# Transformer block on eight cores: the first mixing's residual as an add on VectorE with its products in alternation, a GpSimd wait at the start, and the last norm's scale applied after its product

**Profile.** One profiled execution on the slowest core, in us unless ns is written; L12 is line 12 of the kernel. 1 busy time (PEld: TensorE's weight loads), 2 busy tenths in 40 slices (PEclk: granted clock), 3 DMA queues, 4 the chain that ended last, 5 costly groups with the idle time before them and its releaser, 6 DMA issues.

```text
span 175.9 us, 3833 instructions; the slowest of 8 cores (169.7 to 175.9 us)
## 1 busy us (share of the span) xinstructions
PE 165.2 (94%) x1380; PEld 137.8 (78%) x1380; DVE 133.3 (76%) x253; ACT 121.5 (69%) x250; POOL 79.7 (45%) x159
## 2 busy tenths in 40 slices
PE   7665999899999999999999999999999999999993
PEld 6444877689998898998867778878878788887872
DVE  2496975769999999871615879988988888975471
ACT  4235879573659579596764949999998998776210
POOL 3072160200496444143315857886677711951240
PEclk9997999998889988999999999999999999999999
DMA  5999910196437500700063000000000000000011
GB/s 155 288 224 310 347 67 6 48 408 259 121 121 238 209 30 4 238 0 0 0 242 107 14 1 1 5 5 3 5 3 5 1 1 7 6 3 0 4 59 60
DMA packets 4210, 15.85 MB, mean 90 GB/s; under 512 B 480, under 2 KB 1248, under 8 KB 2784
## 3 DMA queue, kind: packets, MB, share of 16 engines
q1 hardware_dynamic: 4192, 15.62, 26.9%
HBM read 15.02 MB, written 0.52 MB: 88 GB/s over the span
## 4 chain that ended last, share of the span: by engine, by line
PE 84%; DVE 5%; ACT 3%; DMA 3%; issue 1%; SPq 0%; DVEq 0%; ACTq 0%
PE banks L388 36%; PE banks L658 9%; PE banks L635 9%; PE banks L669 9%; PE banks L539 3%; PE banks L469 3%; DMA ct<-in_ctx 3%; PE banks L527 2%; PE banks L616 2%; PE banks L443 1%; DVE turns L952 1%; PE banks L627 1%; PE banks L450 1%; PE banks L430 1%; PE banks L457 1%
## 5 line engine op out<-in xcount | busy, mean ns | idle before, releaser
L1134 DVE TENSOR_REDUCE nmx<-banks 128x1 f32<-128x512 f32 x64 | 41.2, 684 | 6.5 <-PE banks L635 6.2
L888 ACT ACTIVATE wt<-banks 128x512 f32<-128x512 f32 x64 | 34.8, 597 | 4.8 <-PE banks L658 4.0
L635 PE MATMUL banks<-kst,qst 128*128 128x512 f32 x64 | 28.0, 442 | 0.0
L658 PE MATMUL banks<-qst,kst 128*128 128x256 f32 x128 | 25.9, 291 | 0.1
L658 PEld LDWEIGHTS banks<-qst,kst 128*128 128x128 f32 x128 | 20.9, 188 | 4.2 <-ACT wt L888 1.7
L669 PE MATMUL banks<-wt,va 128*17 128x128 f32 x512 | 17.1, 274 | 0.1
L1197 POOL TENSOR_TENSOR rstd<-veps,small_sb 128x1 f32<-128x1 f32 x8 | 4.7, 630 | 25.6 <-DVE veps L971 25.6
L669 PEld LDWEIGHTS banks<-wt,va 128*17 128x17 f32 x512 | 12.6, 97 | 2.6 <-issue 0.5
L801 ACT ACTIVATE gh<-banks,small_sb 128x256 fp32r<-128x256 f32 x16 | 6.8, 477 | 11.3 <-PE banks L388 8.1
L1218 POOL TENSOR_TENSOR kr<-kr,rbuf 128x512 f32<-128x512 f32 x4 | 8.0, 2011 | 14.2 <-DVE kr L1054 14.2
L635 PEld LDWEIGHTS banks<-kst,qst 128*128 128x128 f32 x64 | 12.0, 189 | 3.0 <-issue 2.7
(11 more groups left out here) (210 smaller groups left out, 432.7 us busy)
## 6 DMA issues: line engine op xcount, KB each, us to landing
w1r<-in_w SPq DMA_DIRECT2D x4, 1024.0 KB, 13.5
w2r<-in_w SPq DMA_DIRECT2D x4, 1024.0 KB, 7.0
wkv<-in_wkv SPq DMA_DIRECT2D x2, 512.0 KB, 7.9
w1r<-in_l_wq SPq DMA_DIRECT2D x1, 1024.0 KB, 5.3
w2r<-in_l_wout SPq DMA_DIRECT2D x1, 1024.0 KB, 4.8
w2r<-in_l_wt SPq DMA_DIRECT2D x1, 1024.0 KB, 4.7
ct<-in_ctx SPq DMA_DIRECT2D x2, 256.0 KB, 4.2
x<-in_x SPq DMA_DIRECT2D x1, 512.0 KB, 6.6
```

Of the source, the lines that this page charges most:

```text
L635: pe.matmul(wait_bank(pe, "M", (u, n)), qst[:, u % RING, n // 2, n % 2, :], kst[:, 2 * q + n // 2, :], start=True, stop=True).then_inc(fil ...
L658: mm = pe.matmul(bank[number % SCORE_BANKS][:, pr * 2 * P:(pr + 1) * 2 * P], kst[:, 2 * q + pr, cols(n)], qst[:, u % RING, pr].rearrange(" ...
L888: act.activation(wt[:, number % WT_RING, :], bank[number % SCORE_BANKS], ACT.Exp, scale=float(HD) ** -0.5).then_inc(exp_done, 1)
L1134: dve.tensor_reduce(nmx[:, u, n:n + 1], group(dve, "M", (u, n)), AX.X, ALU.max, negate=True).then_inc(emptied("M", (u, n)), 1)
```

**Timings so far.**

| | value |
|---|---|
| time, median of 3 runs | 177.92 us (176.87 to 178.83) |
| profiled execution, its own time | 177.73 us |
| its span on the slowest core (the eight: 169.7 to 175.9) | 175.9 us |
| PE busy / PEld / DVE / ACT / POOL | 165.2 / 137.8 / 133.3 / 121.5 / 79.7 us |
| mean granted TensorE clock, cores 0 to 7 | 0.982, 0.983, 0.983, 0.974, 0.976, 0.976, 0.976, 0.965 |

**Computes.**

```python
n1 = layernorm(x)                                         # eps 1e-5
energy = (ctx @ Wq.T + bq) @ (ctx @ Wk.T + bk).T          # 512 x 512
x = x + n1 @ softmax(energy).T                            # the first mixing
h = layernorm(x)
x = x + h + route(h) * (gelu(h @ w1 + b1) @ w2 + b2)      # route: sigmoid of the router's score
x = x + attention(layernorm(x) @ Wq1, rope, ctx @ Wkv) @ Wout + bout    # 32 heads of 16
scale = mean(abs(W)); t = clip(round(W / scale), -1, 1)
x = x + layernorm(x) @ (t * scale).T + bias               # the last, ternary product
```

**Change tried.**

- Start: GpSimd waits for the rotary angles (VectorE) before it splits wkv.
- First mixing: the two identity products are gone; VectorE adds x to the finished bank and stores it in x, the norm reads x, and ScalarE's two copies from the bank to x are gone. The eight leading products alternate between the tiles, the XM of tile 0 is closed after 16 products, and tile 0 is normalized ahead of the statistics of tile 1. One piece of w1's rest is made ahead of it on VectorE. The third key product is cut in two around the transposes of tile 1.
- Last norm of tile 1: VectorE only takes off the mean (scaled by D, in two halves) and TensorE transposes that. ScalarE sums its squares and takes the root; the reciprocal, with the ternary scale, is the factor in the last add. Six filler products (HOT) are gone, and the rests' ternary products are issued half by half of the output.
- GpSimd waits for the third norm of tile 0 ahead of one key stage.

```diff
@@ -92,8 +92,8 @@
           ("M", 2, 2), ("S", 4, 0), ("M", 2, 3)]
 STEPS = [e for u in range(UNITS) for e in attention_step(u)]
 STEPS += [("AV", UNITS - 1, 0), ("X4T", 0, 0), ("RO", -1, UNITS - 1), ("OP", 1, 1), ("T", 1, 2), ("OP", 1, 2), ("OP", 1, 3), ("X4R", 0, 0),
-          ("OA", 1, 0), ("LM", 1, 0), ("FF", 0, 0), ("FF", 0, 1), ("FO", 0, 0), ("LN", 3, 1), ("HOT", 2, 6), ("FO", 0, 1), ("X4T", 1, 0), ("X4T", 1, 1),
-          ("X4R", 1, 0), ("X4R", 1, 1), ("FF", 1, 0), ("FF", 1, 1), ("FO", 1, 0), ("FO", 1, 1)]
+          ("OA", 1, 0), ("CN", 1, 0), ("FF", 0, 0), ("FF", 0, 1), ("X4T", 1, 0), ("X4T", 1, 1), ("FO", 0, 0), ("SQ", 1, 0), ("X4R", 1, 0), ("X4R", 1, 1),
+          ("FF", 0, 2), ("FO", 0, 1), ("FF", 1, 0), ("FF", 1, 1), ("FF", 1, 2), ("SC", 1, 0), ("FO", 1, 0), ("FO", 1, 1)]
 ATTENTION
...
@@ -451,11 +457,6 @@
                     if i == CT - 1:
                         tr.then_inc(filled("AT", k), 1)
 
-            def residual(i, first):
-                pe.wait_ge(ld["x"], 16)
-                dst = wait_bank(pe, "XM", i) if first else bank[PLAN["XM", i][0]]
-                pe.matmul(dst, ident, x[:, i, :], start=first, stop=False)
-
             for i in range(CT - 1):
                 transpose_rows(i)
             transpose_tokens("XT", 0, 0)
@@ -466,32 +467,33 @@
 
                 for k in range(k0, k1):
                     done(k)
-                    mm = pe.matmul(bank[PLAN["XM", i][0]], x_[:, k, cols(i)], att_[:, k, :], start=(i == 0 and x_ is xth and att_ is atth and k == 0),
-                                   stop=(att_ is attl and k == CT - 1))
+                    mm = pe.matmul(bank[PLAN["XM", i][0]], x_[:, k, cols(i)], att_[:, k, :], start=(x_ is xth and att_ is atth and k == 0),
+                                   stop=(i == 0 and att_ is attl or i == 1 and x_ is xtl) and k == CT - 1)
                 return mm
 
-            residual(1, True)
-            wait_bank(pe, "XM", 0)
-            pe.wait_ge(xt_hi, 1)
-            mix(0, xth, atth, lambda k: pe.wait_ge(at_hi, k + 1), 0, 2)
-            residual(0, False)
-            mix(0, xth, atth, lambda k: pe.wait_ge(at_hi, k + 1), 2, CT)
+            for k in range(CT):
+                for i in range(T):
+                    if k == 0:
+                        wait_bank(pe, "XM", i)
+                        pe.wait_ge(xt_hi, i + 1)
+                    mix(i, xth, atth, lambda k: pe.wait_ge(at_hi, k + 1), k, k + 1)
             wait_read(pe, "XT", 0)
             mix(0, xtl, atth, lambda k: None)
-            pe.wait_ge(xt_hi, 2)
-            mix(1, xth, atth, lambda k: None)
             mix(0, xth, attl, lambda k: wait_read(pe, "AT", k)).then_inc(filled("XM", 0), 1)
+            mix(1, xth, attl, lambda k: None)
             wait_read(pe, "XT", 1)
-            mix(1, xtl, atth, lambda k: None)
-            mix(1, xth, attl, lambda k: None).then_inc(filled("XM", 1), 1)
+            mix(1, xtl, atth, lambda k: None).then_inc(filled("XM", 1), 1)
+
 
             pe.wait_ge(wkv_hi, 2)
             pe.wait_ge(wkv_lo, 2)
             keys_values("KP", 0, 0)
             transpose_tokens("X2T", 1, 0)
             keys_values("KP", 0, 1)
+            keys_values("KP", 0, 2, (0,), (0,))
             transpose_tokens("X2T", 1, 1)
-            keys_values("KP", 0, 2)
+            keys_values("KP", 0, 2, (0,), (1,))
+            keys_values("KP", 0, 2, (1,))
...
@@ -605,18 +607,21 @@
 
                 s = CHUNK_T % SLOTS
                 pe.wait_ge(t_done, KF)
-                for p, blocks in enumerate(X4_PARTS[i]):
-                    if part == 0:
+                if part == 0:
+                    for p, blocks in enumerate(X4_PARTS[i]):
                         pe.wait_ge(f_hi, sum(map(len, X4_PARTS[:i])) + p + 1)
-                    else:
+                        for half in range(2):
+                            dst = wait_bank(pe, "FF", (i, half)) if p == 0 else bank[PLAN["FF", (i, half)][0]]
+                            for k in blocks:
+                                pe.matmul(dst[:, 0:D // 2], fth[:, k, cols(i)], w2h[s][:, k, half * D // 2:(half + 1) * D // 2], start=(k == 0), stop=False)
+                else:
+                    half = part - 1
+                    for p, blocks in enumerate(X4_PARTS[i]):
                         wait_read(pe, "X4T", (i, p))
-                    for half in range(2):
-                        dst = wait_bank(pe, "FF", (i, half)) if (part, p) == (0, 0) else bank[PLAN["FF", (i, half)][0]]
                         for k in blocks:
-                            mm = pe.matmul(dst[:, 0:D // 2], (fth, ftl)[part][:, k, cols(i)], w2h[s][:, k, half * D // 2:(half + 1) * D // 2],
-                                           start=(part == 0 and k == 0), stop=(part == 1 and k == KF - 1))
-                        if part == 1 and k == KF - 1:
-                            mm.then_inc(filled("FF", (i, half)), 1)
+                            mm = pe.matmul(bank[PLAN["FF", (i, half)][0]][:, 0:D // 2], ftl[:, k, cols(i)],
+                                           w2h[s][:, k, half * D // 2:(half + 1) * D // 2], start=False, stop=(k == KF - 1))
+                    mm.then_inc(filled("FF", (i, half)), 1)
...
@@ -775,21 +776,15 @@
             round_tokens("XT", 0, xth, xt_hi)
             for k in range(CT):
                 act.activation(atth[:, k, :], group(act, "AT", k), ACT.Copy).then_inc(at_hi, 1)
-                if k == 1:
+                if k == 0:
                     round_tokens("XT", 1, xth, xt_hi)
             act.wait_ge(ld_w1[0], 16)
             for k in range(KF):
                 act.activation(w1h[0][:, k], w1r[0][:, k], ACT.Copy).then_inc(w1_first_hi, 1)
             w1_round(1)
             act.activation(warm[:, 2:3], minus_half, ACT.Gelu_apprx_tanh)
-            def read_back(i):
-                act.wait_ge(ln_xn, T + i + 1)
-                act.activation(x[:, i, :], bank[PLAN["XM", i][0]], ACT.Copy).then_inc(emptied("XM", i), 1)
-
-            read_back(0)
             round_tokens("X2T", 0, x2h, x2_hi)
             round_tokens("X2T", 1, x2h, x2_hi)
-            read_back(1)
 
             def gelu_pair(p):
                 c = p // 2
@@ -903,6 +898,13 @@
                     blocks = next(ks for t_, part, ks in T_PARTS if (t_, part) == (u, n))
                     src = group(act, "T", (u, n))[:, 0:len(blocks) * P].rearrange("p (k n) -> p k n", n=P)
                     act.activation(ath[:, blocks[0]:blocks[-1] + 1, cols(u)], src, ACT.Copy).then_inc(at2_hi, 1)
+                elif kind == "CN":
+                    act.activation(warm[:, 1:2], last_eps[:], ACT.Sqrt)
+                elif kind == "SQ":
+                    act.wait_ge(ln_xn, 3 * T + 3)
+                    act.activation(rbuf[:, 1, :], xn[:, u, :], ACT.Square, accum_out=last_squares[:]).then_inc(last_squared, 1)
+                    act.wait_ge(last_squared, 1)
+                    act.activation(last_root[:], last_squares[:], ACT.Sqrt, scale=1.0 / D ** 3, bias=last_eps[:]).then_inc(last_rooted, 1)
                 elif kind == "X4T":
                     rows = slice(X4_PARTS[u][n][0], X4_PARTS[u][n][-1] + 1)
                     src = group(act, "X4T", (u, n)).rearrange("p (k n) -> p k n", k=KF)[:, rows]
...
@@ -1017,11 +1020,9 @@
             for i in range(T):
                 ln_apply(0, i)
             rest_tokens("XT", 0, xtl, xth, xt_hi)
-            for k in range(2):
+            for k in range(CT):
                 att_rest(k)
             rest_tokens("XT", 1, xtl, xth, xt_hi)
-            for k in range(2, CT):
-                att_rest(k)
 
             def w1_rest(c):
                 dve.wait_ge(w1_his, c)
@@ -1035,11 +1036,18 @@
                 dve.wait_ge(w2_his, c + 1)
                 dve.tensor_tensor(w2l[c % SLOTS][:], w2r[c % SLOTS][:], f32(w2h[c % SLOTS][:]), ALU.subtract).then_inc(w2_los, 1)
 
-            for i in range(T):
-                ln_stats_of(1, i, group(dve, "XM", i))
-                ln_variance(1, i)
-            for i in range(T):
-                ln_apply(1, i, bank[PLAN["XM", i][0]])
+            def residual(i):
+                dve.tensor_tensor(x[:, i, :], group(dve, "XM", i), x[:, i, :], ALU.add).then_inc(emptied("XM", i), 1)
+
+            w1_first_rest(0)
+            residual(0)
+            wait_read(dve, "XM", 0)
+            ln_moments(1, 0)
+            residual(1)
+            ln_apply(1, 0)
+            wait_read(dve, "XM", 1)
+            ln_moments(1, 1)
+            ln_apply(1, 1)
             for i in range(T):
                 rest_tokens("X2T", i, x2l, x2h, x2_hi)
             def rotate_keys(i):
...
@@ -1174,10 +1182,24 @@
                     dve.tensor_tensor(atl[:, rows, cols(u)], src, f32(ath[:, rows, cols(u)]), ALU.subtract).then_inc(emptied("T", (u, n)), 1)
                 elif kind == "OA":
                     dve.wait_ge(bout_added, u + 1)
```

(48 more changed lines are left out.)

**Forecast.** The prediction took the chain through short work at start, first mixing and end as the bound, TensorE being busy almost throughout behind the start: 3.4 + 1.5 + 2.0 = 6.9 us off 177.92 gives 171.0, stated as 171.5 us, range 169.3 to 174.5.

**Outcome.** The kernel now needs 3.3% more time.

| | before | changed |
|---|---|---|
| time, median | 178.38 us (176.87 to 191.70, 4 runs) | 183.44 us (182.87 to 184.17, 4 runs) |
| ratio of the comparison | | 1.0333, 95% interval 1.0201 to 1.0465 |
| profiled execution, its time / span of the slowest core | 177.73 / 175.9 us | 182.87 / 181.1 us |
| span of the fastest core of that execution | 169.7 us | 165.2 us |

A forecast was written before the change was run, and what follows sets the result against it.

The forecast's parts named there:

- the three places: Start, first mixing and end: the chain runs through short work with TensorE partly idle, so savings there reach the end.
- The start: VectorE no longer held up by GpSimd: rest of the keys ready near 11.9, 3.6 us earlier; counted as 3.4 us.
- Mixing: First mixing: identity products gone, 0.9 us; tile 0's norm ahead of tile 1's statistics, about 0.6 us; together 1.5 us.
- end: Last residual add to transposes, 3.1 us: statistics, variance, root and scaling leave this path; counted as 2.0 us.
- the weight of the clock: An earlier start may meet a lower clock or a weight load: 171.0 us raised to 171.5; slower given 0.03.
- The slower way that the prediction named: With TensorE idle less, clock about 0.8 for 40 us more, costing some 9 us, time about 180 us; slower 0.03.

**Why the prediction was wrong: three savings came, and a clock that stays low outweighed them.**

The main cause of the measured 183.44 us is a low clock of TensorE on some pair of neighbouring cores (0 and 1, 2 and 3, 4 and 5 or 6 and 7), called a low pair here when its mean clock is below 0.88. In the execution profiled, cores 0 and 1 were granted 0.81 of full speed from 11 us to 172 us and took 180.3 and 181.1 us; the other six cores, at 0.99 to 1.00, took 165.2 to 168.5 us. Every execution of the changed kernel in this comparison whose cores are listed, six in all, had at least one such pair, and the slowest core is the time. Where no pair was low, the same kernel took 168.7 to 169.2 us on one chip and 170.5 to 172.0 us on another (ratio there 0.957, interval 0.953 to 0.961), against 177 to 180 us for the kernel before without such a pair.

Point by point:

- **That a saving at the three places (start, first mixing, end) reaches the end was right on a core that keeps its clock.** Core 7 went from 175.9 to 165.7 us. Its first product of the mixing came at 19.62 us instead of 25.22, 5.6 us earlier; from there to the first product with w1 it took 11.25 us instead of 12.55, 1.3 less; from the first ternary product to the last add 5.11 instead of 7.22, 2.1 less; the long part between gave 1.3 (127.38 instead of 128.67), most likely by the short stretch at 0.81 that only before had there. That is 10.3 us, and the span fell by 10.2.
- **The start was counted at 3.4 us; on core 7 it gave 5.6, and this term was too small.** VectorE's small operation had indeed been held by GpSimd: 2.32 us became 0.21. The Trainium skill, in "SBUF — State Buffer", section "Who interferes with whom", says that VectorE's tensor_scalar can take the ports that it shares with GpSimd, and that whoever comes second waits for the whole instruction; the trace agrees, as the 2.32 us ended with GpSimd's 2.49 us subtraction, which had begun first. The rest of the keys was then ready at 10.94 us, not near 11.9 as counted, and that is about 1 us of the difference. The other 1.1 or so came behind it, where the count lacked the clock: before, the idle TensorE of core 7 had come down to 0.50 (1.2 GHz) when the energy products began, as this row of before shows.

```profile
16.00:17.00 1.00, 1.00 (x4) 0.71 (x4) 0.63 (x1) 0.99 (x2) 0.00 (x0) 0.50 1.10 375
```

- **It was also a saving of some cores alone.** On core 0 of before, GpSimd cost VectorE about 0.9 us (an operation of 1.10 us where 0.21 is usual), and the rest of the keys ended at 11.61 us. Core 7 decided, being the slowest.
- **Mixing and end were counted at 1.5 and 2.0 us and gave 1.3 and 2.1.** The runs bear this out. On one chip, in executions without a low pair, the kernel before took 177.6 us in the middle, with the new mixing and end but without GpSimd's wait at the start 174.5, and with all of it 169.0: 3.1 us for the mixing and the end, 5.5 for the start.
- **The step that failed is the weight of the clock.** The sum gave a lower clock or a weight load 0.5 us together (171.0 to 171.5), and slower a chance of 0.03. What a low pair cost was 10 to 15 us: 180 to 184 us with it, 168.7 to 169.2 without, and on one chip alone 179.6 to 180.9 against these.
- **The slower way that the prediction named, "a level of about 0.8 for 40 us more" at a price of 9 us, was right in kind and off in both sizes.** The level was 0.81, but it came at 11 us and stayed for 160, and it cost far less per us: the low cores took 15 to 16 us more than core 2, about 0.1 us for each us at 0.81, where the prediction counted with more than 0.2. That its 180 us for this case lies near the measured 183 is luck, as the two errors work against each other.
- **The forecast 171.5 us lies inside the 170.5 to 172.0 us of the third chip, and that is luck too.** The change saved 7.5 and 7.9 us there in the middle, against 6.9 in the sum, and that although falls to 0.81 on all cores most likely took some back: without them and without a low pair it saved 8.6 us on the second chip (177.6 to 169.0).

How far the change itself is to blame is open in part. With GpSimd's new wait at the start alone added to the kernel before, 5 of 6 executions had a low pair (186.7 us in the middle), while the changed kernel without that wait had 1 of 11 on two chips. The changed kernel had 3 of 5 on the second of these chips, and, with its wait and TensorE held at the start besides, 8 of 12 on the first; the kernel before had 7 of 13 and 1 of 9. This points to the wait as what raises the share, and speaks against the new mixing and end, but on neither chip are the counts large enough to show it. The low clock comes without the wait too, and the share belongs to the chip as much: on a third chip none of 11 executions of the changed kernel had a low pair, and none of 19 of before. On that chip the change is a gain of 4.3%.

Within low executions the change looks like a gain too: the kernel before took about 191 us in most of them, the changed one 180 to 184; on the one chip that showed both it was 189.7 against 179.6 to 180.9. What was measured as 3.3% slower compares the changed kernel with a low pair with the kernel before without one. One execution of before in that comparison, which the ratio doesn't count, took 191.70 us, the time of its low executions elsewhere. It may also be a comparison of two chips: in the profile of before all eight cores fell to 0.81 for a while, as they do on the third chip, while in every listed execution but one of the changed kernel some cores stayed at 1.00. The chips of that comparison are not known.

What stays open is why the wait has this effect. A pause of some 4 us in TensorE on all cores alike did not stop it (8 of 12 low, the fall at 24 us instead of 11), so an unbroken start is not needed for it. On the third chip, when every second core was held by 11 to 13 us, core 0 kept full clock through a stretch in which it otherwise fell to 0.81 at 15 us, so the load of other cores counts there. The wait makes the cores reach the dense products together: the rest of the keys was ready between 10.6 and 12.0 us on seven of eight cores, where before it was between 10.8 and 15.5, with the two cores of each pair 2.9 to 4.5 us apart. That this is the reason is argued, not shown: the held kernel ran on a chip that had no low pairs at all. It can't be enough by itself either. Cores 4 and 5 of the profiled execution were 0.15 us apart and kept their clock (1.00 and 0.99), and in the execution of 168.74 us all eight cores were ready between 10.9 and 12.3 us and none fell.

The Trainium skill, in "TensorE: Matmul & The Clock Gate", section "Seeing it yourself", tells of a limiter of peak current that brings a die to 13/16 of the clock, once three of its cores run dense products, and holds it while the load lasts. The level agrees, 0.81, and so does that it depends on the cores together. But the rows differ from it in who is hit: cores 0 and 1 were at 0.83 and cores 2 and 3 of the same die at 1.00, with the same work. The measurement decides: here a pair falls together. Nor does the low level last as long as the load everywhere: on cores 0 and 1 it did, from 11 to beyond 170 us, but on the third chip all cores came back to 1.00 while TensorE stayed busy.

**What to carry to other kernels.**

Before a saving is believed, compare the spans and the granted clocks of all cores: here six cores were 2 to 10 us faster and two were 8 and 10 us slower, which is a lower clock and not a longer path. When a change fills TensorE on all cores from early on, put a real chance on a lower clock over the whole span, not on a short dip; its price here was 10 to 15 us, more than the 8 us or so that the change saves. And time such a kernel on several chips, counting how often the low clock comes, before judging a change by one median.

**What the runs showed of the hardware that was not expected.**

- In the traces of the changed kernel, of before with the wait and of the hold on all cores, the granted clock of a pair of neighbours fell to 0.81 within 1 us of each other (at 11, 16 and 24 us) and stayed there, or within 0.01 of it, to 170 us or beyond; the other pair of the same die was at 0.98 to 1.00 in the mean. The short fall of before came pair by pair as well: at 38 us on cores 4 and 5, near 40 on 0 and 1, near 42 on 2 and 3 and on 6 and 7.
- On a third chip all eight cores fall to 0.81 for 5 to 25 us at a time and come back; the changed kernel took 170.5 to 172.0 us there, 1.3 to 3.3 us more than its 168.7 to 169.2 us with all cores near full clock.
- At 0.81 a weight load of the attention stage took 218 ns on average instead of 188, a factor of 1.16 and not 1/0.81 = 1.23; the whole span of the low cores was longer by 1.09 to 1.10.
- A branch in SyncE with one transfer of a few bytes and its wait held TensorE on the odd cores by 11.3 to 13.0 us; with three transfers it was 14.3 to 15.4. Two transfers more cost some 3 us, so most of the hold lies in the branch or in the first transfer, which the rows don't tell apart.
